# A graph layer whose first stage is re-ordered, with edge loads in pairs and visits of TensorE moved

### What is the reference?

```python
h = jnp.maximum(_layernorm(x), 0.0)
msg_in = jnp.concatenate([h[src], edges], axis=-1)          # 212500 x (256 + 64)
messages = msg_in @ W_message
agg = jax.ops.segment_sum(messages, dst, num_segments=12500)
u = layer_norm(jax.nn.relu(agg) + h, ln_aggr_scale, ln_aggr_bias)
for i, (W, b) in enumerate(mlp):                            # three layers, 256 x 256
    y = u @ W + b
    u = u + (relu(y) if i < 2 else y)
out = x + layer_norm(h + u, ln_out_scale, ln_out_bias)
```

### What was edited?

In the first stage five raw groups stand among the chunks, behind chunks 4, 6, 9, 11 and 12, where three stood behind chunks 8, 10 and 12. The keys of the receivers are loaded behind five chunks and prepared later. Each load of edge features takes two groups and waits for both. In the first round TensorE closes the block, does the last tile and frees the group, and then makes the visit. In the last round it does the layers of a visit ahead of the tiles of the group, and closes and transposes the sums ahead of the last tile. VectorE writes the closing column at the start of its visit, behind the copy of the earlier sums, instead of in its middle.

```diff
         UNITS.append(("chunk", n))
-        if n < NX - 1 and (NX - n) % 2 == 0 and NX - n <= 6:
+        if n in (4, 6, 9, 11, 12):
             UNITS.append(("raw", sum(kind == "raw" for kind, _ in UNITS)))
+    HOTS = len(UNITS)
...
-    EARLY = UNITS.index(("raw", 1))
+    KEYS = UNITS.index(("raw", 0))
...
             def load_edges(k, i, count):
                 sp.wait_ge(group_free, count)
-                sp.dma_start(ring[:, k * G:(k + 1) * G, D:F], edges[0, :, bass.ds((i * RG + k) * G, G), :]
-                             ).then_inc(edges_in[k], 16)
+                sp.dma_start(ring[:, k * G:(k + 2) * G, D:F], edges[0, :, bass.ds((i * RG + k) * G, 2 * G), :]
+                             ).then_inc(edges_in[k // 2], 16)
...
-            load_x(0)
-            load_x(1)
+            for n in range(XS):
+                load_x(n)
             sp.dma_start(last_i[:, :], dst[P - 1:P, :].partition_broadcast(P)).then_inc(last_in, 16)
             sp.dma_start(dst_i[:, :], dst).then_inc(dst_in, 16)
-            for n in range(2, XS):
-                load_x(n)
...
-                if n in (NX - 4, NX - 2):
-                    load_edges((n - NX + 4) // 2, 0, (n - NX + 4) // 2 + 1)
+                if n == NX - 4:
+                    load_edges(0, 0, 2)
...
             with nc.Fori(1, ROUNDS - 1, engines=[mybir.EngineType.SP], hint_back_edge=True) as i:
-                for k in range(RG):
-                    load_edges(k, i, i * RG + k + 1)
+                for k in range(0, RG, 2):
+                    load_edges(k, i, i * RG + k + 2)
                 load_rows(i)
...
-        def pe_visit(pe, n, sel, close):
+        def pe_layers(pe, n, close=None):
             pe.wait_ge(z_ready, n + 1)
             transposed(z, zT).then_inc(zT_done, 1)
-            close()
+            if close is not None:
+                close()
...
             layer_matmuls(0, uT, y[0]).then_inc(y_ready[0], 1)
+
+        def pe_sums(pe, n, sel):
             pe.wait_ge(block_saved, n + 1)
             sums_transposed().then_inc(st_done, 1)
             open_acc(sel)
...
+                if last_by == "last":
+                    with nc.tensor.If(closes > 0):
+                        pe_layers(pe, visit)
+                        nc.tensor.nop()
                 for j in range(tiles - 1):
                     rows_of(j)
                     tile(j)
                 rows_of(tiles - 1)
+                if last_by == "raw":
+                    with nc.tensor.If(closes > 0):
+                        close()
+                        nc.tensor.nop()
+                    tile(tiles - 1).then_inc(group_free, 1)
+                    with nc.tensor.If(closes > 0):
+                        pe.wait_ge(params_in, PARAMS)
+                        pe.wait_ge(w2_ready, 1)
+                        pe_visit(pe, visit, steered[VSEL], None)
+                        nc.tensor.nop()
+                    return
                 with nc.tensor.If(closes > 0):
-                    if last_by == "raw":
-                        pe.wait_ge(params_in, PARAMS)
-                        pe.wait_ge(w2_ready, 1)
-                    pe_visit(pe, visit, steered[VSEL], close)
+                    if last_by == "last":
+                        close()
+                        pe_sums(pe, visit, steered[VSEL])
+                    else:
+                        pe_visit(pe, visit, steered[VSEL], close)
                 tile(tiles - 1).then_inc(group_free, 1)
...
         def dve_visit(dve, n, close=None):
...
+            if close is not None:
+                dve.wait_ge(ST_ready, n + 1)
+                close()
             dve.wait_ge(late_in, n * 32 + 32)
...
             nc.vector.tensor_tensor(u2[:, :], u1[:, :], r[1], ALU.add).then_inc(u2_ready, 1)
-            if close is not None:
-                close()
...
+            x_moments(0)
+            cast_iotas()
+            x_finish(0)
+            parts = {KEYS: shift_lasts, KEYS + 1: check_keys, KEYS + 3: relative_keys, KEYS + 5: closing_places, KEYS + 6: steering}
+            for u in range(1, len(UNITS)):
+                if u >= HOTS and u < HOTS + AHEAD:
+                    first_onehots(u - HOTS)
                 x_moments(u)
-                if u < EARLY and u in parts:
+                if u in parts:
                     parts[u]()
```

More of the change, by code:

```diff
@@ L245, in build @@
         gathered = [sem(f"gathered{q}") for q in range(RG * PAIRS)]
-        edges_in = [sem(f"edges_in{k}") for k in range(RG)]
+        edges_in = [sem(f"edges_in{k}") for k in range(0, RG, 2)]
         group_free = sem("group_free")
@@ L349, in _ @@
             sp.dma_start(wm[0:DE, 2, :], w_message[D:F, :]).then_inc(params_in, 16)
-            for k in range(2, RG):
-                load_edges(k, 0, k + 1)
+            for k in range(2, RG, 2):
+                load_edges(k, 0, k + 2)
             for s in range(XS):
@@ L368, in _ @@
             with nc.Fori(1, ROUNDS - 1, engines=[mybir.EngineType.SP], hint_back_edge=True) as i:
-                for k in range(RG):
-                    load_edges(k, i, i * RG + k + 1)
+                for k in range(0, RG, 2):
+                    load_edges(k, i, i * RG + k + 2)
                 load_rows(i)
-            for k in range(RG):
-                load_edges(k, ROUNDS - 1, (ROUNDS - 1) * RG + k + 1)
+            for k in range(0, RG, 2):
+                load_edges(k, ROUNDS - 1, (ROUNDS - 1) * RG + k + 2)
             sp.wait_ge(tables, 1)
@@ L378, in _ @@
                     with nc.sync.Fori(0, ROUNDS) as i:
-                        for k in range(RG):
-                            load_edges(k, i, p * NG + i * RG + k + 1)
+                        for k in range(0, RG, 2):
+                            load_edges(k, i, p * NG + i * RG + k + 2)
                 nc.sync.nop()
@@ L474, in pe_visit @@
             open_acc(sel)
+        def pe_visit(pe, n, sel, close):
+            pe_layers(pe, n, close)
+            pe_sums(pe, n, sel)
         def pe_end(pe, close):
@@ L530, in group @@
                 closes, visit = steered[CLOSES], floored(nc.tensor, visit_reg, regs[VISIT])
-                pe.wait_ge(edges_in[k], (p * ROUNDS + i + 1) * 16)
+                pe.wait_ge(edges_in[k // 2], (p * ROUNDS + i + 1) * 16)
                 pe.wait_ge(onehots, p * NG + g + 1)
@@ L576, in group @@
                 rows_of(tiles - 1)
-                with nc.tensor.If(closes > 0):
-                    if last_by == "raw":
+                if last_by == "raw":
[4 more added lines that the diff above has]
+                    with nc.tensor.If(closes > 0):
                         pe.wait_ge(params_in, PARAMS)
                         pe.wait_ge(w2_ready, 1)
-                    pe_visit(pe, visit, steered[VSEL], close)
+                        pe_visit(pe, visit, steered[VSEL], None)
+                        nc.tensor.nop()
+                    return
+                with nc.tensor.If(closes > 0):
+                    if last_by == "last":
[3 more added lines that the diff above has]
+                        pe_visit(pe, visit, steered[VSEL], close)
                 tile(tiles - 1).then_inc(group_free, 1)
@@ L694, in x_to_h @@
                 op.then_inc(h_ready if kind == "chunk" else raw_ready, 1)
-            act.wait_ge(lasts_ready, 1)
-            nc.scalar.activation(blk[:, 1:T + 1], last_i[:, :], ACT.Copy).then_inc(blocks_ready, 1)
             x_root(0)
-            act.wait_ge(dst_in, 16)
-            nc.scalar.activation(dst_f[:, :], dst_i[:, :], ACT.Copy).then_inc(dst_ready, 1)
-            for u in range(1, len(UNITS)):
+            x_to_h(0)
+            x_root(1)
+            for u in range(2, len(UNITS)):
                 x_root(u)
-                if u == 2:
+                if u == len(UNITS) - 1:
+                    for s in range(XS):
+                        act.wait_ge(h_stored[s], 16 * len(range(s, NX, XS)))
+                    act.dma_start(h_in[:, :], h_blocks[:, 0, :]).then_inc(h_in_in, 16)
+                    act.dma_start(h_late[:, :], h_blocks[:, 0, :]).then_inc(late_in, 16)
+                    act.dma_start(x_late[:, :], x_blocks[:, 0, :]).then_inc(late_in, 16)
+                    act.dma_start(dump, o[:, :]).then_inc(out_stored, 16)
+                x_to_h(u - 1)
+                if u == KEYS:
+                    act.wait_ge(lasts_ready, 1)
+                    nc.scalar.activation(blk[:, 1:T + 1], last_i[:, :], ACT.Copy).then_inc(blocks_ready, 1)
+                    act.wait_ge(dst_in, 16)
+                    nc.scalar.activation(dst_f[:, :], dst_i[:, :], ACT.Copy).then_inc(dst_ready, 1)
+                elif u == KEYS + 1:
                     act.wait_ge(rel_ready, 1)
@@ L710, in _ @@
                                          accum_out=wrong[:, 1:2]).then_inc(wrong_ready, 1)
-                x_to_h(u - 1)
             act.wait_ge(params_in, PARAMS)
             nc.scalar.activation(row_bank[:, :], rows[:, 0:2 * D], ACT.Copy).then_inc(rows_ready, 1)
```

(18 more changed lines are left out.)

### Where does the old version spend its time?

The page is one execution under the profiler, slowest core; times in us unless marked ns, Lnnn a source line. Parts: engine busy times, 40 slices in busy tenths (PEclk is TensorE's granted clock), DMA queues, the critical chain, the costliest instruction groups (busy, mean ns, idle before and its releaser), DMA issues.

```text
span 3568.2 us, 41741 instructions
## 1 busy us (share of the span) xinstructions
PE 1750.9 (49%) x6722; PEld 1264.1 (35%) x6723; DVE 980.1 (27%) x4118; ACT 398.9 (11%) x1191; POOL 1581.0 (44%) x1645
## 2 busy tenths in 40 slices
PE   0275535545545446535446535436346336346348
PEld 0154323334423334423324324324234224234226
DVE  4742212222222123212223222113223213123115
ACT  3711001001001001001001001000001001011002
POOL 7155535435435345535335435335346345445340
PEclk9887767767767767767768767768678677677679
DMA  7843433333333333433333333324324324324322
GB/s 262 238 122 95 105 81 92 93 90 96 100 80 95 86 94 93 108 82 95 89 92 96 101 80 96 88 74 111 84 78 121 78 76 111 94 78 118 81 77 61
DMA packets 369197, 356.13 MB, mean 100 GB/s; under 512 B 256288, under 2 KB 312672, under 8 KB 369152
## 3 DMA queue, kind: packets, MB, share of 16 engines
q0 software_dynamic: 78576, 214.67, 20.9%
q1 hardware_dynamic: 232672, 88.13, 10.5%
q10 hardware_dynamic: 57904, 52.85, 4.8%
HBM read 329.01 MB, written 26.48 MB: 100 GB/s over the span
## 4 chain that ended last, share of the span: by engine, by line
SPq 52%; issue 36%; PE 6%; another core or an unknown queue 2%; DVE 1%; ACT 1%; DMA 1%; DVEq 0%; ACTq 0%
SPq L365 43%; SPq L303 5%; SPq L318 2%; SPq L304 2%; PE acc_banks L562 1%; PE agg_bank L447 1%; PE agg_bank L452 1%; PE y_bank L435 1%; PE z_bank L435 1%; DMA ring<-h_table 0%; ACT xs L693 0%; PE acc_banks L570 0%; ACT ring L693 0%; DVE x_stats L967 0%
## 5 line engine op out<-in xcount | busy, mean ns | idle before, releaser
L396 POOL DMA_INDIRECT ring<-h_table,src_all x1573 | 1515.1, 963 | 1899.2 <-PE acc_banks L562 1390.2
L562 PE MATMUL acc_banks<-ring,onehot 128*128 128x320 f32 x3322 | 1043.1, 473 | 481.4 <-DMA ring<-h_table 327.7
L562 PEld LDWEIGHTS acc_banks<-ring,onehot 128*128 128x128 f32 x3322 | 693.1, 212 | 806.7 <-issue 593.8
L1091 DVE TENSOR_SCALAR onehot<-iota,dst_rel 128x128 f32<-128x128 f32 x1664 | 371.5, 296 | 930.9 <-PE acc_banks L562 632.5
L435 PE MATMUL z_bank<-uT,wl 128*128 128x128 f32 x784 | 169.3, 385 | 608.8 <-ACT uT L610 583.6
L750 DVE TENSOR_TENSOR visit_rows<-agg_bank,visit_rows 128x256 f32<-128x256 f32 x98 | 41.6, 424 | 1476.6 <-remote 828.5
L610 ACT ACTIVATE uT<-z_bank,fp 128x128 f32<-128x128 f32 x196 | 79.1, 453 | 2648.6 <-remote 1472.2
L435 PEld LDWEIGHTS z_bank<-uT,wl 128*128 128x128 f32 x784 | 150.1, 285 | 630.1 <-ACT uT L610 604.2
L441 PE MATMUL z_bank<-ident,z 128*128 128x128 f32 x196 | 41.4, 296 | 566.8 <-DMA ring<-h_table 563.7
L441 PEld LDWEIGHTS z_bank<-ident,z 128*128 128x128 f32 x196 | 27.6, 150 | 591.0 <-issue 570.2
L447 PE MATMUL agg_bank<-wm,ST 128*128 128x256 f32 (+1 forms) x582 | 183.1, 432 | 45.9 <-issue 45.9
(11 more groups left out here) (168 smaller groups left out, 1064.3 us busy)
## 6 DMA issues: line engine op xcount, KB each, us to landing
ring<-edges SPq DMA_DIRECT2D x208, 256.0 KB
ring<-h_table SPq DMA_DIRECT2D x3072, 1.0 KB
ring<-h_table,src_all POOLq DMA_INDIRECT x1573
xs<-x SPq DMA_DIRECT2D x14, 896.0 KB
h_table<-xs SPq DMA_DIRECT2D x14, 896.0 KB
h_in<-h_table ACTq DMA_DIRECT2D x98, 128.0 KB
visit_rows<-h_table ACTq DMA_DIRECT2D x98, 128.0 KB
visit_rows<-x ACTq DMA_DIRECT2D x98, 128.0 KB
```

The costliest lines, as they stand in the source:

```text
L396: nc.gpsimd.indirect_dma_start(out=ring[:, g % RG * G + j, 0:D], out_offset=None, in_=rows, in_offset=bass.IndirectOffsetOnAxis(ap=src_all ...
L562: return nc.tensor.matmul(acc_of(at), onehot[:, (k % OG) * G + j, :], ring[:, k * G + j, :], start=False, stop=True, skip_group_check=True)
L1091: op = nc.vector.tensor_scalar(onehot[:, ((k + AHEAD) % OG) * G + j, :], iota[:, :], dst_rel[:, bass.ds((g + AHEAD) * G + j, 1)], None, AL ...
```

### How long did it take before?

| | before |
|---|---|
| median of 3 runs | 3580.41 us (3569.76 to 3610.11) |
| profiled execution, its own time and span | 3569.76 us, 3568.2 us |
| TensorE matmul busy | 1750.9 us (49%) |
| TensorE weight load busy | 1264.1 us (35%) |
| VectorE busy | 980.1 us (27%) |
| ScalarE busy | 398.9 us (11%) |
| GpSimd busy | 1581.0 us (44%) |
| mean granted clock of TensorE | 0.74 |
| chain that ended last: queue of SyncE; issue; TensorE | 52%; 36%; 6% |
| of that, line 365 (row loads) | 43% |
| data moved by DMA | 356.13 MB, mean 100 GB/s |

### What was expected?

The prediction took SyncE's queue to bound the long middle stage. From 3580 us it took 55 for the middle and 12 for the start and added 2 for the end, giving 3515 us, range 3462 to 3578.

### Faster or slower?

Run time went up by 2.0%.

The change made the kernel slower. The median went from 3590.19 us (12 runs, 3569.37 to 3614.57) to 3661.24 us (12 runs, 3657.56 to 3670.96). The ratio is 1.0198, with a 95% interval from 1.017 to 1.0225, or about 71 us more.

The account below looks back on a forecast made before the run.

Parts of the forecast that it names:

- the earlier column: End of the kernel: the earlier closing column makes VectorE wait for the sums, about 2 us lost with the rearranged visits.
- What bounds the middle: Long middle stage, 24 rounds of 64 tiles: SyncE's queue sets the pace, a round of about 135 us.
- The gain of the edge pairs: Middle stage: eight edge issues become four, freeing some 4 us or about 0.5 us a round, about 55 us in all.
- a pair costs one issue: SyncE's edge loads in the middle: a pair takes one issue's time, about 1.15 us with what surrounds it.
- The start: First stage, up to SyncE's first row issue at 245.99 us: expected some 12 us earlier.
- raw groups fill a gap: First stage: raw groups fill part of the 23.58 us ScalarE idled for a late chunk.
- The end: Last visits: only rearranged on an engine that was full; with VectorE's wait for the sums, about 2 us lost.
- The strongest way to the other side: Full queue or gathers hold back row issues, VectorE's later visits cost the start its gain: 3585 us; slower had chance 0.07.
- Its other half: Middle stage: a full queue or the gathers hold back row issues, so time freed by pairs is waited in the rows.

### Why was the prediction wrong?

**The main cause.** The kernel became 71 us slower (3590.19 to 3661.24 us) where 65 us less was forecast. VectorE's closing column, the one-hot by which TensorE closes a block, is most of the loss: it is now written at the start of VectorE's visit, behind the copy of the transposed sums. With it in its old place again the changed kernel took 1.0033 of the time before instead of 1.0198, 59 us less; added alone to the kernel before it took 1.0139, 48 us more. With the column behind a wait that VectorE's chain had anyway, and with the last round undone, the kernel took 1.0067, so about 37 us of it, give or take 12, is the wait for the copy. This is the step of the prediction that failed: it priced the earlier column at no more than 2 us, together with the end, and put its cost in the long middle at nothing. It did not ask what a later VectorE, busy only 27% of the span, would meet. VectorE's one-hots moved into the time in which GpSimd gathers, where many steps of the sequencers of VectorE and SyncE take 0.70 us instead of 0.04 to 0.23 us. Such slow steps rose on VectorE from 596 to 939, and SyncE, whose single-row loads set the round, issued 936 rows in that time instead of 1073. Its row loads went from 121.44 to 124.63 us a round.

That VectorE's slow steps take their time from SyncE is argued and not shown. For it speaks that rows with three of them inside took 3.67 us and rows with none 1.91 us. Against a plain taking of turns speaks that 410 of VectorE's 939 slow steps ran partly at the same time as one of SyncE's. No run isolates it: the one with more register steps on VectorE compiled to the kernel before.

**The sum.** Measured one by one, on more than one chip, the parts are +48 us for the column alone, +22 us at the start, +10 us at the end and -14 us for the pairs of edge loads, 66 of the 71 us.

**What bounds the middle** was right: SyncE's row loads, the edge loads and a gap of 3.8 us behind them set the round in both traces, and TensorE waited for the rows, 42.22 us at the end of the last round of the middle.

**The gain of the edge pairs** had the right sign and was mis-sized. A second step that failed is that a pair costs one issue, as issue time did not seem to follow the bytes, which was to free some 4 us in a round without a late visit. One issue of 512 KB took a median of 1144 ns, against 678 ns for 256 KB, and the edge loads of a round went from 9.59 to 8.76 us on average. The shortest went from 8.3 to 8.7 us down to 7.0 to 7.6 us, about 1.3 us and not 4 us. The pairs alone gave 0.9964 of the time before, 14 us and not 55 us. In the Trainium skill, "DMA: Bandwidth & Descriptors", section "Anatomy of one DMA — SWDGE (gpsimd) path", many descriptors can be emitted on GpSimd's path before their cost shows. On SyncE's the trace has 466 ns more for twice the data, so the cost shows already.

**The start** was forecast 12 us earlier and came 21.7 us later. The step that failed is that raw groups fill a gap in which ScalarE waits for a late chunk. In the changed kernel ScalarE still idled 24.26 and 17.96 us, the second time ahead of a raw group. It waited for VectorE's statistics: while GpSimd gathered the raw rows, until 83 us, VectorE had gaps of up to 7.6 us between its instructions, and ScalarE's square roots came 28.0 us apart (at 42.97 and 70.97 us). These gaps began at 17 us, where in the kernel before they began near 50 us. So the fifth chunk was stored 36 us later than before (from 96.43 us on instead of 60.08 us).

Nor did the prediction ask what the same edit takes out of other gaps. The preparation of the keys had stood on VectorE between 11 and 48 us, while chunks were under way. It now stands in the stretch from 90 us on; from 107 to 137 us VectorE is busy 9.8 or 9.9 us of every 10 (timeline of VectorE after):

```profile
99.46 1.89 DVE L1029 SCALAR_TENSOR_TENSOR visit_rows<-blk,dst_f 128x1664 f32<-128x1664 f32 x1 [4.15 <-ACT dst_f L740]
101.27 1.88 DVE L1030 SCALAR_TENSOR_TENSOR dst_rel<-blk,dst_f 128x1664 f32<-128x1664 f32 x1
...
111.77 1.95 DVE L1041 SCALAR_TENSOR_TENSOR dst_rel<-blk,per_block,dst_f 128x1664 f32<-128x1664 f32 x1
...
120.36 1.84 DVE L1051 TENSOR_REDUCE blk_sum<-blk 1x208 f32<-1x1664 f32 x1
```

These and the smaller ones add to about 15 us on VectorE, and 6.8 us on ScalarE. The last chunk was stored 24 us later than before. With the old first stage and all else changed, the first row load stood at 242.8 us instead of 267.7 us. How much of this is the earlier gaps, the keys, or the two more raw groups ahead of the last chunk wasn't separated.

**The end** was taken as a mere rearrangement. It took 9.9 us more, and that was alike in every profiled kernel: 92.6 to 94.5 us where the visits of the last round were split into layers ahead of the tiles and sums behind them, against 82.3 to 84.5 us where they were whole (timeline of TensorE after):

```profile
3589.21 0.70 PE L577 MATMUL acc_banks<-ring,close_hot 128*128 x2
3590.53 0.55 PE L458 MATMUL st_bank<-ident,S_cur 128*128 128x128 f32 x3 [0.62 <-ACT S_cur L658]
...
3591.05 0.70 PE L569 MATMUL acc_banks<-ring,onehot 128*128 128x320 f32 x2
3592.96 4.58 PE L569 MATMUL acc_banks<-ring,onehot 128*128 128x320 f32 x16 [1.21 <-issue]
```

In the whole visit, the layers stood between the close and the transposes and hid ScalarE's copy of the sums. Now TensorE waits 0.62 us for it, and 1.0 to 1.2 us more behind the last tile, in each of the three visits of the last round. From the whole visit ahead of them to the last tile it is 58.4 us where it was 50.6 us; over all profiled kernels it is 58.4 to 61.6 us with split visits and 50.2 to 51.4 us with whole ones. The other 2 us of the difference are luck: the whole visit ahead took 9.7 us at a mean granted clock of 0.56, and before 7.7 us at 0.72, and kernels that differ nowhere in this visit had anything from 7.1 us at 0.78 to 9.7 us at 0.56.

**The strongest way to the other side** that the prediction gave named VectorE's later visits, but as a cost of the start alone and with 3585 us, 76 us under the 3661 us that came. Its other half, that freed time is waited in the row loads, did not happen: with the pairs alone in the kernel before, the row loads took 121.05 us a round.

**What stays open.** With the column early but without a wait of its own the kernel took 1.0068, where the new start and the pairs make about 1.002. The 0.5% lies in SyncE's row loads, 123.12 us a round, and with the column behind the milder wait they took 122.77 us. Yet VectorE had 611 and 541 slow steps there, as in the kernel before (596 and 620 in two executions). So a part of the column's price comes by a way that these steps don't show. The order of TensorE's work in the visits of the first round, another part of the change, had no run of its own.

### What carries over to other kernels?

An engine with a low busy share can still set the pace of another through what it runs beside: here an instruction of 0.35 us, moved with a wait to the start of a visit on an engine that was 27% busy, cost about 50 us. Before moving such work, look in the timeline at what the other queues do at its new time, and count the steps that are slow there. When work is moved into an idle stretch, look at what leaves one: here the keys left the gaps that hid them. And before merging DMAs to save issues, take the issue time of two sizes of the same shape from a trace.

### What did the runs show of the hardware?

- While GpSimd issues indirect gathers, many register steps of SyncE's and VectorE's sequencers, and SyncE's steps that issue DMAs, take 0.70 us, where the same take 0.04 to 0.23 us outside. It is not all of them: from 374 us on and within 2.5 us of the start of a gather, about a third of SyncE's steps of these kinds before (1152 of 3380) and 41% after (1160 of 2851). Semaphore instructions hardly are slow (5 of VectorE's 932 before, 20 of 1028 after). A single-row load of three steps takes 0.41 us outside and on average 1.83 us (before) to 2.11 us (after) among the gathers. What resource is shared was not found.
- One more wait, already met, in each visit of VectorE's loop brought about 5 loads of 8 KB a round in the queue of instructions (31 to 156 packets in all), at a ratio of 1.0016 (0.9995 to 1.0037). The Trainium skill, "Runtime: NRT & Kernel Launch", section "Instruction fetch mechanics", has the sequencer fetch its next page while it runs the present one, the cost mostly hidden. This run agrees.
